# Feed-forward weights loaded in five larger groups in steps 0 to 2, their maxima taken in five operations, one scale chain for both

### What does this kernel compute?

```python
def quantize_w8_per(w, axis):
    amax = jnp.clip(jnp.max(jnp.abs(w), axis=axis, keepdims=True), 1e-08, None)
    scale = 127.0 / amax
    w_q = jnp.clip(jnp.round(w * scale), -128.0, 127.0) / scale
    return _ste(w, w_q)
W_in_sim = quantize_w8_per(W_in, axis=0)      # one scale for each of 1024 columns
W_out_sim = quantize_w8_per(W_out, axis=1)    # one scale for each of 1024 rows
x = x + xattn(layernorm(x), ctx, ctx, wq, wk, wv, wo)
x = x + ffn(layernorm(x), W_in_sim, b_in, W_out_sim, b_out)
```

### What was edited?

The sync queue loads the weights in five groups of four or two chunks, each with a semaphore of its own: W_in's first four chunks in step 0, its other four and W_out's first two in step 1, and the rest of W_out in step 2. One maximum is taken for each group: two in step 2, then one in each of steps 3, 4 and 5. The maxima of both weights lie side by side in one tile, so that the floor, the inversion and the scaling are done once, in steps 6, 7 and 8, on 16 columns instead of twice on 8. The largest of W_out's maxima is taken in step 9. What ScalarE and TensorE do with the results, and in which step, is not changed.

```diff
-W_LOAD = 2
+FF_GROUPS = ((0, 4), (4, 8), (0, 2), (2, 6), (6, 8))
+MAXIMA = 5
 W_STEP = 10
...
+        w_max = sb("w_max", [P, 2 * FC], F32)
+        w_up = sb("w_up", [P, 2 * FC], F32)
+        win_max, wout_max = w_max[:, 0:FC], w_max[:, FC:2 * FC]
+        win_up, wout_up = w_up[:, 0:FC], w_up[:, FC:2 * FC]
...
+            def load_ff(n):
+                dst, w = ((w_in_raw, w_in), (w_out_raw, w_out))[n > 1]
+                a, b = FF_GROUPS[n]
+                sp.dma_start(dst[:, a:b], w.rearrange("(c p) d -> p c d", p=P)[:, a:b]).then_inc(s_w_ff[n], 16)
...
                 if t == 0:
                     load_wo()
+                    load_ff(0)
                 if t == 1:
                     sp.dma_start(inv32[:, :, :], inv_table).then_inc(S["direct_in"], 16)
-                for c in (4 * (t - W_LOAD), 4 * (t - W_LOAD) + 2):
-                    if 0 <= c < FC:
-                        sp.dma_start(w_in_raw[:, c:c + 2], ...).then_inc(S["w_in_loaded"], 16)
-                    if FC <= c < 2 * FC:
-                        sp.dma_start(w_out_raw[:, c - FC:c - FC + 2], ...).then_inc(S["w_out_in"], 16)
-                if t == W_LOAD + FC:
+                    load_ff(1)
+                    load_ff(2)
+                if t == 2:
+                    load_ff(3)
+                    load_ff(4)
+                if t == W_STEP:
...
-            def largest_w(raw, top_, k, chain):
-                V.tensor_reduce(top_[:, k:k + 1], raw[:, k, :], AX_X, ALU.max, apply_absolute_value=True).then_inc(S[chain], 1)
+            def largest_w(n):
+                raw, top_ = ((w_in_raw, win_max), (w_out_raw, wout_max))[n > 1]
+                a, b = FF_GROUPS[n]
+                dve.wait_ge(s_w_ff[n], 16)
+                V.tensor_reduce(top_[:, a:b], raw[:, a:b, :], AX_X, ALU.max, apply_absolute_value=True).then_inc(S["w_chain"], 1)
+            def floor_w():
+                dve.wait_ge(S["w_chain"], MAXIMA)
+                V.tensor_scalar(w_max[:, :], w_max[:, :], TINY, None, ALU.max).then_inc(S["w_chain"], 1)
+            def invert_w():
+                dve.wait_ge(S["w_chain"], MAXIMA + 1)
+                V.reciprocal(w_up[:, :], w_max[:, :]).then_inc(S["w_chain"], 1)
+            def scale_w():
+                dve.wait_ge(S["w_chain"], MAXIMA + 2)
+                V.tensor_scalar(w_up[:, :], w_up[:, :], INT8, None, ALU.mult).then_inc(S["w_in_scaled"], 1)
+            def largest_w_out():
+                dve.wait_ge(S["w_chain"], MAXIMA + 1)
+                V.tensor_reduce(wo_part, wout_max, AX_X, ALU.max).then_inc(S["w_out_scaled"], 1)
...
             def weights(t):
-                if t == 4:
-                    dve.wait_ge(S["w_in_loaded"], 16 * FC // 2)
-                if 4 <= t < 6:
-                    for k in range(4):
-                        largest_w(w_in_raw, win_max, (t - 4) * 4 + k, "win_chain")
-                if t == 6:
-                    floor_w(win_max, "win_chain")
-                    dve.wait_ge(S["w_out_in"], 16 * FC // 2)
-                    for k in range(2):
-                        largest_w(w_out_raw, wout_max, k, "wout_chain")
-                if t == 7:
-                    invert_w(win_max, win_up, "win_chain")
-                if t == 8:
-                    scale_w(win_up, "win_chain").then_inc(S["w_in_scaled"], 1)
-                m = (t - W_STEP) // 2 + 2
-                if t % 2 == 0 and 2 <= m < FC:
-                    largest_w(w_out_raw, wout_max, m, "wout_chain")
-                if t % 2 == 0 and m == FC:
-                    floor_w(wout_max, "wout_chain")
-                if t % 2 == 0 and m == FC + 1:
-                    invert_w(wout_max, wout_up, "wout_chain")
-                if t % 2 == 0 and m == FC + 2:
-                    scale_w(wout_up, "wout_chain")
-                    V.tensor_reduce(wo_part, wout_max[:, :], AX_X, ALU.max).then_inc(S["w_out_scaled"], 1)
+                if t == 2:
+                    largest_w(0)
+                    largest_w(1)
+                if 3 <= t < 6:
+                    largest_w(t - 1)
+                if t == 6:
+                    floor_w()
+                if t == 7:
+                    invert_w()
+                if t == 8:
+                    scale_w()
+                if t == 9:
+                    largest_w_out()
```

More of the change, by code:

```diff
@@ L239, in xattn_ffn_kernel @@
         pair = lambda n: bank[n][:, :].rearrange("p (b d) -> p b d", b=2)
-        names = """const_in direct_in w_in_loaded w_out_in b_in_in b_out_in w_in_scaled ln1_stats
+        names = """const_in direct_in b_in_in b_out_in w_in_scaled ln1_stats
             ln2_stats v_done kq_done vt_out q_out terms_done sums_done inv_done sc_top hd_done
@@ L249, in xattn_ffn_kernel @@
             c_hi_dve c_lo c_f c_out first_int y_inverse bias_chain bias_ready kp_done kf_out w2_done
-            rsum_chain mt_zero half_ready win_chain wout_chain center w_mean w_centred w_in_i w_in_staged w_out_scaled
+            rsum_chain mt_zero half_ready w_chain center w_mean w_centred w_in_i w_in_staged w_out_scaled
             w_out_i wout_ready qp_done qf_out xt_high xt_ready ln_pow scales_done bt_done
@@ L258, in xattn_ffn_kernel @@
         s_win = sem("s_win")
+        s_w_ff = [sem(f"s_w_ff{n}") for n in range(5)]
         s_w_in = [sem(f"s_w_in{n}") for n in range(4)]
@@ L365, in step @@
                     load_wo()
+                    load_ff(0)
                 if t == 1:
                     sp.dma_start(inv32[:, :, :], inv_table).then_inc(S["direct_in"], 16)
-                for c in (4 * (t - W_LOAD), 4 * (t - W_LOAD) + 2):
-                    if 0 <= c < FC:
-                        sp.dma_start(w_in_raw[:, c:c + 2], w_in.rearrange("(c p) d -> p c d", p=P)[:, c:c + 2]).then_inc(S["w_in_loaded"], 16)
-                    if FC <= c < 2 * FC:
-                        sp.dma_start(w_out_raw[:, c - FC:c - FC + 2], w_out.rearrange("(c p) n -> p c n", p=P)[:, c - FC:c - FC + 2]).then_inc(S["w_out_in"], 16)
-                if t == W_LOAD + FC:
+                    load_ff(1)
[4 more added lines that the diff above has]
+                if t == W_STEP:
                     sp.dma_start(b_in_sb[:, :], b_in.rearrange("(c p) -> p c", p=P), allow_slow_non_contiguous=True).then_inc(S["b_in_in"], 16)
```

### Where does the old version spend its time?

One profiled execution on the slowest core, in us unless ns is written; L12 is line 12 of the kernel. 1 busy time (PEld: TensorE's weight loads), 2 busy tenths in 40 slices (PEclk: granted clock), 3 DMA queues, 4 the chain that ended last, 5 costly groups with the idle time before them and its releaser, 6 DMA issues.

```text
span 1049.5 us, 30279 instructions
## 1 busy us (share of the span) xinstructions
PE 1016.4 (97%) x9870; PEld 760.5 (72%) x9870; DVE 985.6 (94%) x2836; ACT 885.8 (84%) x1573; POOL 514.6 (49%) x742
## 2 busy tenths in 40 slices
PE   7999999999999999999986999999999999999998
PEld 5788888888888888888865444444444888888887
DVE  4999999999999999999987999999997999999998
ACT  4677888888888888888867788888888999999996
POOL 6889999999999999999964200000001000000000
PEclk9999999999999999999999999999999999999999
DMA  6544433444445444444421598999989999999995
GB/s 193 166 138 132 156 126 135 129 130 131 130 133 166 132 143 134 131 130 132 131 72 52 172 337 300 313 312 298 299 300 358 358 359 347 360 354 353 344 365 195
DMA packets 145305, 226.89 MB, mean 216 GB/s; under 512 B 76321, under 2 KB 87713, under 8 KB 141089
## 3 DMA queue, kind: packets, MB, share of 16 engines
q1 hardware_dynamic: 144368, 224.59, 63.3%
q10 hardware_dynamic: 816, 0.79, 0.2%
HBM read 121.26 MB, written 83.89 MB: 195 GB/s over the span
## 4 chain that ended last, share of the span: by engine, by line
PE 71%; ACT 2%; DVE 1%; issue 1%; SPq 1%; POOL 1%; DMA 0%; DVEq 0%; ACTq 0%; POOLq 0%
PE sums L685 21%; PE bank L654 11%; PE sums L654 11%; PE sums L488 5%; PE sums L501 4%; PE bank L533 4%; PE sums L558 4%; PE bank L574 4%; PE sums L519 3%; PE bank L545 3%; PE sums L691 1%; SPq L338 1%; SPq L378 0%; PE bank L519 0%; DMA arena<-in_x_turned 0%
## 5 line engine op out<-in xcount | busy, mean ns | idle before, releaser
L685 PE MATMUL sums<-wout,arena 128*128 128x256 f16 x2048 | 229.8, 273 | 1.2 <-DVE arena L1568 1.2
L685 PEld LDWEIGHTS sums<-wout,arena 128*128 128x128 f16 x2048 | 197.0, 98 | 32.4 <-DVE arena L1561 7.3
L1568 DVE SCALAR_TENSOR_TENSOR arena<-arena,wout_rel 128x512 f16<-128x512 int16 x256 | 180.4, 746 | 2.0 <-ACT arena L951 0.9
L654 PE MATMUL sums<-arena,win 128*128 128x512 f16 x512 | 115.9, 379 | 1.1 <-DVE arena L1513 0.9
L654 PE MATMUL bank<-arena,win 128*128 128x512 f16 x512 | 115.7, 379 | 0.0
L1532 DVE TENSOR_REDUCE hmax_all<-arena 128x1 f32<-128x1024 f32 x96 | 111.2, 1211 | 2.9 <-ACT arena L908 2.9
L1129 POOL CAST store_x<-one 128x1 bf16<-128x1 f32 x1 | 0.2, 189 | 220.0 <-DVE one L1550 220.0
L951 ACT ACTIVATE arena<-arena,wout_rel 128x512 f16<-128x512 int16 x159 | 106.2, 706 | 0.0
L908 ACT ACTIVATE arena<-sums,b_in_sb,z_scale 128x512 f32<-128x512 f32 x128 | 97.4, 778 | 9.8 <-PE sums L654 5.1
L944 ACT ACTIVATE arena<-arena,one 128x1536 int16<-128x1536 f32 x63 | 99.2, 1575 | 4.5 <-DVE arena L1568 3.0
L501 PE MATMUL sums<-store_x,arena 128*128 128x256 f16 x768 | 94.3, 272 | 2.8 <-ACT arena L705 2.0
(11 more groups left out here) (152 smaller groups left out, 2350.3 us busy)
## 6 DMA issues: line engine op xcount, KB each, us to landing
hidden_scratch<-arena SPq DMA_DIRECT2D x32, 1536.0 KB, 5.5
arena<-hidden_scratch SPq DMA_DIRECT2D x64, 768.0 KB, 6.8
arena<-in_ctx_turned SPq DMA_DIRECT2D x64, 256.0 KB, 2.9
arena<-in_x_turned SPq DMA_DIRECT2D x64, 256.0 KB, 3.3
arena<-in_x SPq DMA_DIRECT2D x64, 256.0 KB, 3.6
x_scratch<-arena SPq DMA_DIRECT2D x64, 256.0 KB, 3.4
arena<-x_scratch SPq DMA_DIRECT2D x32, 512.0 KB, 5.8
out<-arena SPq DMA_DIRECT2D x31, 512.0 KB, 4.4
```

What stands on the lines that cost most here:

```text
L654: last = nc.tensor.matmul(bank[f][:, :].rearrange("p (n t) -> p n t", n=4), win16[:, f, c, :], xt[q % 3][:, s, :, c, :], start=s == 0 and ...
L685: last = nc.tensor.matmul(bank[m * 2 + k // 2][:, k % 2 * D:(k % 2 + 1) * D], gbuf[:, s, f, k * P:(k + 1) * P], wout16[:, f, :], start=f = ...
L1568: V.scalar_tensor_tensor(gbuf[:, 1, f, :], hq[:, f, :], wout_rel[:, f:f + 1], gbuf[:, 0, f, :], ALU.mult, ALU.subtract).then_inc(S["c_lo"], 1)
```

### What were the times without the change?

| | |
|---|---|
| Time, median of 3 runs | 1052.65 us (1051.55 to 1053.36) |
| Profiled execution: its time | 1051.32 us |
| Profiled execution: span of the trace | 1049.5 us |
| PE busy | 1016.4 us (97%) |
| DVE (VectorE) busy | 985.6 us (94%) |
| ACT (ScalarE) busy | 885.8 us (84%) |
| POOL (GpSimd) busy | 514.6 us (49%) |
| Mean load on the memory | 216 GB/s |

### Faster or slower?

New time over old: 0.9967, so close to no change.

The changed kernel takes 1049.35 us (median of 9 runs, 1048.05 to 1051.20), against 1052.78 us for the kernel before (9 runs beside them, 1050.50 to 1054.66). The ratio is 0.9967, with a 95% interval of 0.9956 to 0.9978: 3.5 us faster (1052.78 x 0.0033), between 2.3 and 4.6 us. The trace of the changed kernel has a span of 1047.7 us, from an execution of 1049.51 us.

The account below looks back on a forecast made before the run. The prediction took VectorE to bound the kernel where the change acts: 7.6 us removed less 3.0 us left gives 4.6 us net, less 0.4 us for the loads, forecasting 1048.5 us, range 1046.0 to 1051.5.

Parts of the forecast that it names:

- The main cause, as forecast: First stage, steps from 4 on: VectorE shows no idle time, so removing 7.6 us of its operations shortens the stage.
- The maxima of steps 2 and 3 fall into waits: Fill: two maxima in step 2, about 2.3 us, fit a 2.59 us wait; step 3's, 0.6, fits one of 0.73.
- The feared case: Fill: wide groups land late, VectorE waits in step 2, turned inputs slip 2 us at steps 1 to 3; about 1054.5 us.
- A step without weight work takes 8.31 us, so each operation removed shortens the stage by its whole distance: First stage from step 4: 8.31 us without weight work, 8.63 with one maximum; removed operations count fully, together 7.6 us.
- PE, also nearly full, may take back a little: After VectorE is relieved, PE may take back a little of the gain; no size given.
- 3.0 us of weight work stay on the path: Steps 4 and 5: maxima of 1.1 and 0.6 us; then floor 0.55, inversion 0.11, scaling 0.52, last maximum 0.15.
- The larger loads in the fill cost 0.4 us: Fill: 1.25 MB more asked for before step 3's loads, while ScalarE already waits 4.6 us; 0.4 us taken off.
- the 4.6 forecast: First stage: net gain of 4.6 us, from 7.6 us removed and 3.0 us left on the path, before the loads' 0.4.

### Why was the prediction right, and what it mis-sized?

The forecast was 1048.5 us, with 1046.0 to 1051.5 as its range. Measured were 1049.35 us, against 1052.78 for the kernel before in the same runs.

**The main cause, as forecast: VectorE time was taken out of steps that VectorE bound. Ten of the sixteen chunks of the weights went into time in which it had waited for TensorE, and the second scale chain went away.** Between the start of step 3 and that of step 29 the changed kernel took 217.97 us against 221.54, that is 3.57 less, and the measured gain is 3.5 us (2.3 to 4.6). Of the 3.57, 0.75 lie in steps 3 to 9, 1.85 in steps 10 to 21, which lost six single maxima, and 0.96 in steps 22 to 27, which lost the second chain. With the early loads, the early place of the maxima and the single chain, but with sixteen narrow maxima, these steps took 217.93 us and the kernel was 2.6 us faster than before (ratio 0.9975, 0.9964 to 0.9986). With the five wide maxima and the single chain, but placed in steps 4 to 12, only 1.1 us were gained (ratio 0.9990, 0.9981 to 0.9999). With the earlier loads alone nothing was gained (1.0002, 0.9993 to 1.0011). So the early place is needed for most of the gain. The single chain was in every faster kernel, and no run has the early place without it: its share, at most the 0.96 us of steps 22 to 27, is read from the steps and not shown by a run.

**"The maxima of steps 2 and 3 fall into waits": right.** They took 2.34 and 0.65 us, in waits that had been 2.59 and 0.73 us long, and the step from the first MAX8 to the second stayed at 8.18 us. A four-chunk maximum placed in step 7 lengthened that step by its full 1.12 us. The feared case, that VectorE waits in step 2 for groups that land late, did not come: the trace has no wait of VectorE for a weight, and the one wait left before the first MAX8 is 0.24 us, for TensorE.

**"A step without weight work takes 8.31 us, so each operation removed shortens the stage by its whole distance": this step was off by a term, about 0.9 us.** In the kernel before, steps of 8.31 and mostly 8.63 us came in turn, and the forecast read the short one as the bound. It was the bound of VectorE alone. TensorE needs 8.355 us for a step. Before, a long and a short step took 16.94 us together, more than two of TensorE's (16.71), so it kept up, and from 160 to 240 us it waited for VectorE three times, 0.7 us in all; how it followed within the short steps was not looked into. With the long steps gone it waited no more, and the steps settled at 8.355 us. So 19 steps from step 10 on gave back 19 x 0.045 = 0.86 us. They were 2.82 us shorter; 3.19 us of operations were removed from them, and a gap of 0.38 us on VectorE at 173.09 us went too. The kernel with the new loads alone had this gap as well, at 173.20, and none of the four kernels without a maximum there had a wait on VectorE at this place; its cause is open, and the forecast, which saw no idle time on VectorE, had no term for it. The other 0.1 us is in steps of the kernel before that ran a little longer than 8.31 and their operation, as step 28 with 8.36. With VectorE relieved of another 0.5 us in each of 48 steps, the step stayed at 8.35 us, VectorE waited for TensorE 47 times, 21.3 us in all, and the kernel took 1049.1 us (ratio 0.9965). The forecast had named this term ("PE, also nearly full, may take back a little"), but put no number on it.

**"3.0 us of weight work stay on the path": too small by 0.7 us.** Steps 3 to 9 became 0.75 us shorter, where 1.46 were forecast. Nearly 0.6 of the missing 0.7 lie in step 6. The floor over 16 columns cost 0.84 us there, and not the 0.55 taken from those over 8 columns (0.58 and 0.51). And the step took 8.83 us, 0.28 more than the floor and the rest of the step as it had been before (7.71); 0.2 of that is a pause ahead of L1218 that the profile puts on no engine. Step 9, with the last maximum, took 8.46 us against 8.31 before, the 0.15 that were forecast. The floor in the kernel with the late chain, in step 9, took 0.39 us from its start to the next, so its 0.84 is not a fixed price of 16 columns; what set it was not tried.

**"The larger loads in the fill cost 0.4 us": the number agreed, the cause isn't shown.** The first MAX8 started at 24.44 us instead of 24.02. But with the new loads alone it started at 24.11, with the loads moved back to steps 2 to 5 at 24.23, and in the other two kernels with early loads at 24.30 and 24.11. ScalarE's waits for the turned x in the first 70 us, 4.6 us before, were 5.1 in the changed kernel, 4.2, 4.9 and 5.4 in the other three with early loads, and 5.2 with the loads moved back. Single traces scatter by more than the loads can be seen to add. The runs bound the cost of the loads: at most 0.0011 of 1052, 1.2 us. (The forecast counted 1.25 MB more ahead of the loads of step 3. By the diff it is 1.25 MB ahead of those of step 2 and 1.5 MB ahead of those of step 3.)

**That the sum came so near is in part luck.** Two terms missed to the same side, 0.86 us for TensorE's pace and 0.7 for the single chain. Against them stood the gap of 0.38 us that went unforeseen, and 0.1 of longer steps: 4.6 - 0.86 - 0.7 + 0.38 + 0.1 = 3.5. The 0.4 us taken off for the loads, whose cause isn't shown, stood in for part of what TensorE took back.

**Width counted for little.** Four single maxima took 1.28 to 1.31 us to the next start, one wide operation over the same data 1.11 (39.69 to 40.80). This agrees in kind with the Trainium skill, "VectorE: DVE Perf Modes", section "The TRN2 errata — SBUF-src ops pay a fixed extra latency per instruction", by which each instruction pays a fixed extra latency, so that a small operation pays relatively more. The rows put the saving at (1.31 - 1.11) / 3 = 0.07 us for each instruction that disappears, when they follow one another closely. A wait that the operations fit into hides that: eight single maxima in step 2 took 2.60 us to the next start, two wide ones 2.34, and both fitted. The changed kernel and the one with narrow maxima differ by 0.8 us in their ratios (0.9967 and 0.9975), with intervals that overlap.

### What carries over to other kernels?

Put work that can be done at any time into the waits of the pipeline's fill before making it cheaper: a four-chunk maximum left the step lengths as they were from step 2 and cost 1.12 us in step 7. When long and short steps alternate, don't take the short one for the bound; look in a stretch without the extra work for the steady step, and set the gain by that: here 8.355 us, to be read from 279 us on in the kernel before, where most steps take 8.35 or 8.36. Between 160 and 240 us VectorE was 98% busy and TensorE 99%. An engine so close beside another has little to give: here TensorE took back 0.86 us of the 4.6 forecast.

### What did the runs show of the hardware?

A TENSOR_REDUCE of 256 float32 values for each partition took 0.41 us, of 512 values 0.68, of 1024 values 1.19, and of 32 values 0.18. Two or more in a row start 0.33 us apart at 256 values, since the next starts before the one before has ended.

The floor, a TENSOR_SCALAR over 16 columns, took 0.92 to 0.94 us in step 6 of three kernels and 0.47 in step 9 of another. For such small operations a duration taken from one place doesn't carry to the next.

TensorE's granted clock in the thin end of the first stage differed from trace to trace: 0.91 and 1.00 in the windows of 540 to 560 and 560 to 580 us before the change, 0.83 and 0.91 after it, and 0.91 and 0.91 with the new loads alone, with the late place and with the narrow maxima. Between two kernels of the same time, before and with the new loads alone, which reached 542.8 us together, it went with 1.22 us by the first rounding of x, a third of the effect that was measured. A difference of single traces over this stretch is no measure of a change of this size.
